# A fused Mamba-2 and feed-forward kernel on one core: the first norm done by quarters, ScalarE's first period in another order, and the residual of the last steps in pieces

### Which function is being tuned?

```python
x = x + layernorm(mamba2(layernorm(x)))
x = x + layernorm(ffn(layernorm(x)))

# mamba2: 128 heads of 64, state 128, 8 groups, conv of 4 taps, chunks of 128
gate, xBC, dt = split(h @ in_proj_w.T)
x, B, C = split(silu(conv(xBC)))
dt = clip(softplus(dt + dt_bias), 0.001, 100); dA = -dt * arange(1, 129)
cs = cumsum(dA) in each chunk
Y = (C B^T * exp(cs_l - cs_s) * tril) @ (x dt) + C @ carried_state * exp(cs) + x * D
out = rmsnorm_by_group(Y * silu(gate)) * norm_w @ out_proj_w.T

# ffn, 1376 hidden channels: each linear is x w^T + 2 (x a^T) b^T, rank 16
g = silu(lin1(x)) * lin3(x);  out = lin2(g)
```

### Which lines change?

It touches the two ends of the kernel and leaves periods 2 to 16 as they were.

- First norm: statistics and scale of the two halves of batch 0 are made one after the other; each quarter (128 tokens) is transposed into a bank of its own, and the step-size products of quarters 0 and 1 stand ahead of the transposes of quarters 2 and 3.
- First period: the 16 clamps of the first chunk's decays move from ScalarE to VectorE, behind its last taps; ScalarE's exponentials move behind the last SiLU.
- Period 1: the transposes, products with dt and scores of chunks 1 to 3 stand behind the first projection of their own step, where those of chunks 1 and 2 stood at the end of the step before; the softplus and the sums of batch 1's step sizes have other places.
- Last period: the residual is added quarter by quarter between the gate products; the middle norm moves later; the high parts of the second chunk's output stand ahead of its squares, and the sum of squares behind the product; GpSimd's norm scales have other places.
- Feed-forward block: the low-rank slice A of batch 1 is loaded one place sooner; in the last tile the low-rank part of w2 is made ahead of the hidden products. At the very end all four final adds stand behind both scales.

The diff, cut to its core:

```diff
@@ -92,10 +92,10 @@
             every += [("w1", b, o), ("w3", b, o), ("aux", b, o)]
             if (b, o) == (0, 0):
                 every.append(("B2", b, o))
+            if o + 1 == OT and b + 1 < BATCH:
+                every.append(("A", b + 1, 0))
             if o:
                 every.append(("w2", b, o - 1))
-        if b + 1 < BATCH:
-            every.append(("A", b + 1, 0))
         every.append(("w2", b, OT - 1))
     return every
...
+            def first_scale(half, eps_done, done):
+
+                at = slice(2 * half, 2 * half + 2)
+                pool.wait_ge(s_mv, 2 * half + 2)
+                pool.tensor_scalar(lnr[:, 0, at], mv[:, at, 1], EPS, None, ALU.add).then_inc(eps_done, 1)
+                pool.wait_ge(eps_done, 1)
+                pool.tensor_tensor(lnr[:, 1, at], lnr[:, 0, at], half_neg[:, 0:2], ALU.pow).then_inc(done, 1)
+
             pool.wait_ge(s_half, 1)
-            norm_scale(("in", 0))
+            first_scale(0, s_lne0, s_lnr0)
+            advance(("dt", 0, 0))
+            first_scale(1, s_lne, s_lnr)
...
@@ -580,9 +602,7 @@
                 for c in range(NC):
                     step(t, c)
             step(LAST, 0)
-            norm_scale(("attn", 0))
             step(LAST, 1)
-            norm_scale(("mid", 0))
             step(LAST, 2)
             step(LAST, 3)
...
@@ -691,7 +711,7 @@
                 for h in range(2):
                     part = pm[:, d, h * HH:(h + 1) * HH, :]
                     act.wait_ge(s_rel, 4 * pair(u, c) + 2 * h + 2)
-                    act.activation(part, part, ACT.Exp, scale=-1.0).then_inc(s_exp, 1)
+                    act.activation(part, part, ACT.Exp, scale=1.0 if (u, c) == (0, 0) else -1.0).then_inc(s_exp, 1)
...
@@ -751,21 +771,29 @@
                     second_sizes(t, c, n)
                 if not ring:
                     if a is not None:
-                        for n in (a, z):
-                            squares(w, n, 0)
-                            squares(w, n, 1)
+                        squares(w, a, 0)
+                        squares(w, a, 1)
+                        if t == LAST:
+                            y_high(w, z, 0)
+                            y_high(w, z, 1)
+                        squares(w, z, 0)
+                        squares(w, z, 1)
                     if v is not None and c == 0:
                         keep_b(v)
                     if follows is not None:
                         for q in range(4):
                             clamped(*follows, q)
-                if a is not None:
...
+                if (t, c) == (1, 0):
+                    softplus_exp(1)
                 if len(ring) <= 4 and follows is not None:
                     decays(*follows)
+                if (t, c) == (1, 0):
+                    softplus_log(1)
...
-            def softplus(b):
+            def part_high(j):
+
+                act.wait_ge(s_tr, j + 1)
+                act.copy(xT_h[:, 0, :, tok(j)], by_kt(bank[T_BANKS[j]])).then_inc(s_trh, 1)
...
+            def first_part(j):
+                act.wait_ge(s_less, 1 + j // 2)
+                act.activation(scratch(0, j), acc[:, 0, j, :], ACT.Identity, bias=less[:, j:j + 1], scale=lnr[:, 1, j:j + 1]).then_inc(s_xna, 1)
+
...
+            first_part(1)
+            advance(("dt", 0, 0))
+            part_high(0)
+            part_high(1)
+            first_part(3)
             advance(RING[0])
-            act.wait_ge(s_less, 1)
-            for j in (2, 3):
-                act.activation(scratch(0, j), acc[:, 0, j, :], ACT.Identity, bias=less[:, j:j + 1], scale=lnr[:, 1, j:j + 1]).then_inc(s_xna, 1)
-            for kt in range(KT):
-                token_high(("in", 0), kt, bank[T_BANKS[kt]])
+            part_high(2)
+            part_high(3)
             advance(RING[SW - 1])
...
             conv_silu(0, 2)
             tap_first(4)
-            clamped(0, 0, 0)
             tap_first(5)
-            clamped(0, 0, 1)
+            conv_silu(0, 3)
             tap_first(6)
-            clamped(0, 0, 2)
-            clamped(0, 0, 3)
-            decays(0, 0)
-            conv_silu(0, 3)
             conv_silu(0, 4)
             tap_first(7)
             conv_silu(0, 5)
             conv_silu(0, 6)
             conv_silu(0, 7)
+            decays(0, 0)
...
@@ -890,16 +926,17 @@
                 for o in range(OT):
                     if o + 1 < OT:
                         advance(("aux", b, o + 1))
+                    if n_tile[b, o] == BATCH * OT:
+                        advance(("w2", b, o))
                     hidden(b, o)
+                    advance(("w2", b, o))
                     if o + 1 == OT and b + 1 < BATCH:
-                        advance(("A", b + 1, 0))
                         low_high(b + 1)
-                    advance(("w2", b, o))
                     if b == 0 and o == T_MID1:
...
@@ -1046,7 +1083,7 @@
                 if v is not None:
                     if c == 0:
                         mask_base(v)
-                    if not ahead(c):
+                    if not ahead(t, c) and not behind(t, c):
                         with_dt(v, c)
                         scores(v, c)
...
@@ -1058,20 +1095,29 @@
                             gated(w, s[2])
                         advance(ahead_of(s))
                         seen += 1
+                        if seen == 1 and behind(t, c):
+                            with_dt(v, c)
+                            scores(v, c)
                         if seen == 2 and v is not None:
                             y_half(v, c, 0)
+                        if (t, c, seen) == (1, 1, len(ring)):
+                            keep_cumulative(1)
                         if seen == min(4, len(ring)) and v is not None:
                             y_half(v, c, 1)
                             state(v, c)
-                        if seen == min(5, len(ring)) and v is not None:
+                        if seen == min(5, len(ring)) and v is not None and ahead(t, c + 1):
                             with_dt(v, c + 1)
                             scores(v, c + 1)
                         extra(n)
                 else:
                     if len(ring) > 0:
                         taps(u, ring[0][2])
+                    if behind(t, c):
+                        with_dt(v, c)
+                        scores(v, c)
                     if w is not None:
                         reduced(w, O_AT[c][0])
+                    extra(0)
...
+            def first_clamps(half):
+
+                if half == 0:
+                    dve.wait_ge(s_cs[0], 16)
+                    dve.wait_ge(s_gs[0], 16)
+                for h in range(half * HH, (half + 1) * HH):
+                    last = dve.tensor_scalar(pm[:, 0, h, :], pm[:, 0, h, :], gs[:, 0, R_CS, h:h + 1], 0.0, ALU.subtract, ALU.min)
+                    if h % 4 == 3:
+                        last.then_inc(s_rel, 1)
...
+            def first_stats(half):
+                for j in (2 * half, 2 * half + 1):
+                    dve.bn_stats(stat[:, j, :], input_part(j)).then_inc(s_bn, 1)
+                for j in (2 * half, 2 * half + 1):
+                    dve.wait_ge(s_bn, j + 1)
+                    dve.bn_aggr(mv[:, j, :], stat[:, j, :]).then_inc(s_mv, 1)
...
+            def first_norm(half, scale, done):
+
+                at, j = slice(2 * half, 2 * half + 2), 2 * half
+                dve.wait_ge(scale, 1)
+                dve.scalar_tensor_tensor(less[:, at], mv[:, at, 0], -1.0, lnr[:, 1, at], op0=ALU.mult, op1=ALU.mult).then_inc(s_less, 1)
+                dve.tensor_scalar(scratch(0, j), acc[:, 0, j, :], mv[:, j, 0:1], lnr[:, 1, j:j + 1], ALU.subtract, ALU.mult).then_inc(done, 1)
...
-            stats(("in", 0), input_part)
-            first_norm()
-            for kt in range(KT):
-                token_low(("in", 0), kt, bank[T_BANKS[kt]])
+            first_stats(0)
+            first_norm(0, s_lnr0, s_xn0)
+            first_stats(1)
+            part_low(0)
+            first_norm(1, s_lnr, s_xn)
+            for j in range(1, NC):
+                part_low(j)
...
-            second_sizes = {(0, 0): step_sizes, (1, 0): step_clip, (1, 2): keep_cumulative}
+            for half in range(2):
+                first_clamps(half)
+            second_sizes = {(0, 0): step_sizes, (1, 0): step_clip}
...
-            def residual(b):
-                dve.wait_ge(s_xres[b], 16 * NC)
-                dve.wait_ge(s_xn, NORMS["attn", b])
-                for j in range(NC):
-                    last = dve.tensor_tensor(acc[:, b, j, :], acc[:, b, j, :], x_ch[:, 1 + b, j, :], ALU.add)
-                last.then_inc(s_x1, 1)
+            def residual(b, j):
+                if j == 0:
+                    dve.wait_ge(s_xres[b], 16 * NC)
+                    dve.wait_ge(s_xn, NORMS["attn", b])
+                dve.tensor_tensor(acc[:, b, j, :], acc[:, b, j, :], x_ch[:, 1 + b, j, :], ALU.add).then_inc(s_x1, 1)
...
             def tail1(n):
```

(142 more changed lines are left out.)

4 lines of the change are left out of this document (1 added, 3 removed).

### Where does the old version spend its time?

How to read it: one execution, slowest core, us unless ns; L and a number is a source line. 1 busy time by engine, 2 the same in 40 slices (tenths; PEclk the granted TensorE clock), 3 DMA queues, 4 the chain that set the end, 5 groups by cost and what they waited for, 6 DMA issues and landing times.

```text
span 1886.3 us, 27985 instructions
## 1 busy us (share of the span) xinstructions
PE 1808.1 (96%) x9906; PEld 1466.1 (78%) x9906; DVE 1377.9 (73%) x2141; ACT 1304.6 (69%) x2532; POOL 789.2 (42%) x611
## 2 busy tenths in 40 slices
PE   6878999999999999999999999999999998899998
PEld 5657888888878888787878788888888876678786
DVE  4678877887778778887788787868787877635432
ACT  4878777796868676867788687767877775243343
POOL 2322525353434343444444343434353524446453
PEclk9999999999999999999999999999999999899999
DMA  3336433343334333534352326343533342224252
GB/s 121 136 107 196 124 118 101 123 134 112 94 124 148 107 121 101 170 101 127 101 164 85 125 75 175 93 135 93 167 105 122 105 158 82 69 74 123 77 162 67
DMA packets 134105, 222.68 MB, mean 118 GB/s; under 512 B 11600, under 2 KB 65616, under 8 KB 125520
## 3 DMA queue, kind: packets, MB, share of 16 engines
q1 hardware_dynamic: 133968, 220.91, 37.9%
HBM read 215.62 MB, written 5.24 MB: 117 GB/s over the span
## 4 chain that ended last, share of the span: by engine, by line
PE 77%; ACT 11%; DVE 4%; issue 3%; DMA 2%; POOL 2%; SPq 1%; ACTq 0%; DVEq 0%; POOLq 0%
PE bank L1364 21%; PE bank L1366 20%; PE bank L1365 20%; PE bank L1421 5%; ACT pm L686 5%; PE bank L1431 4%; PE bank L1403 3%; PE bank L1413 3%; DMA raw<-w_stream 2%; ACT sg L716 1%; ACT sw_h L617 1%; ACT L672 1%; POOL yT_l L510 1%; ACT x_ch L667 1%; DVE x_ch L919 1%
## 5 line engine op out<-in xcount | busy, mean ns | idle before, releaser
L473 POOL TENSOR_TENSOR sw_l<-raw,sw_h 128x512 fp32r<-128x512 f32 x334 | 435.7, 1310 | 799.6 <-ACT sw_h L617 799.3
L1364 PE MATMUL bank<-xT_h,sw_h 128*128 128x512 f32 x1336 | 545.2, 408 | 3.2 <-ACT x_ch L795 2.0
L1366 PE MATMUL bank<-xT_l,sw_h 128*128 128x512 f32 x1336 | 523.1, 392 | 0.0
L1365 PE MATMUL bank<-xT_h,sw_l 128*128 128x512 f32 x1336 | 522.6, 391 | 0.0
L919 DVE SCALAR_TENSOR_TENSOR x_ch<-bank,cpar,x_ch 128x511 f32<-128x511 f32 (+2 forms) x384 | 286.8, 748 | 114.1 <-ACT x_ch L667 105.0
L686 ACT ACTIVATE pm<-pm,gs 128x128 f32<-128x128 f32 x1024 | 320.2, 394 | 0.0
L1364 PEld LDWEIGHTS bank<-xT_h,sw_h 128*128 128x128 f32 x1336 | 252.6, 189 | 65.5 <-issue 13.3
L1365 PEld LDWEIGHTS bank<-xT_h,sw_l 128*128 128x128 f32 x1336 | 252.7, 189 | 55.8 <-issue 6.9
L1366 PEld LDWEIGHTS bank<-xT_l,sw_h 128*128 128x128 f32 x1336 | 252.2, 189 | 55.0
L1364 PE MATMUL bank<-wo_h,yT_h 128*128 128x512 f32 x600 | 242.9, 405 | 16.8 <-POOL yT_l L510 12.8
L1366 PE MATMUL bank<-wo_l,yT_h 128*128 128x512 f32 x600 | 235.8, 393 | 0.0
(11 more groups left out here) (119 smaller groups left out, 2551.5 us busy)
## 6 DMA issues: line engine op xcount, KB each, us to landing
raw<-w_stream SPq DMA_DIRECT2D x352, 256.0 KB, 4.9
pm<-css SPq DMA_DIRECT2D x64, 1024.0 KB, 4.9
ebc<-ecs SPq DMA_DIRECT2D x96, 256.0 KB, 4.9
raw<-f_stream SPq DMA_DIRECT2D x91, 256.0 KB, 2.8
acc<-x_in SPq DMA_DIRECT2D x8, 256.0 KB, 4.8
gsd<-acc SPq DMA_DIRECT2D x2, 1024.0 KB, 4.9
gs<-gsd SPq DMA_DIRECT2D x16, 128.0 KB, 4.6
x_ch<-x_in SPq DMA_DIRECT2D x8, 256.0 KB, 5.5
```

Of the source, the lines that this page charges most:

```text
L473: pool.tensor_tensor(sw_l[:, d, :], src, sw_h[:, d, :].bitcast(fp32), ALU.subtract).then_inc(s_lo, 1)
L1364: pe.matmul(to, lh, rh, start=first, stop=False)
L1365: pe.matmul(to, ll, rh, start=False, stop=False)
L1366: return pe.matmul(to, lh, rl, start=False, stop=last)
```

### How long did it take before?

| | |
|---|---|
| time, median of 3 | 1889.59 us (1888.58 to 1889.63) |
| the profiled execution's own time | 1888.1 us, span 1886.3 us |
| TensorE matmul busy (PE) | 1808.1 us, 96% of the span |
| VectorE (DVE) | 1377.9 us, 73% |
| ScalarE (ACT) | 1304.6 us, 69% |
| GpSimd (POOL) | 789.2 us, 42% |
| mean granted TensorE clock | 0.99 |

### Did it help?

Run time went down by 0.93%.

The changed kernel takes 1870.4 us (median of 4, 1869.77 to 1872.89) against 1889.09 us for the kernel before beside it: a ratio of 0.9907, 95% interval 0.9891 to 0.9923. The profiled execution has a span of 1869.0 us, against 1886.3 us. TensorE's matmul time is the same in total (1808.2 us against 1808.1 us), so the 17.3 us between the two spans are, in total, idle time of TensorE: 78.2 us before, 60.8 us after.

A forecast was written before the change was run, and what follows sets the result against it. The prediction took TensorE to bound the kernel, busy in 1808.1 of 1886.3 us. Its terms, 4 + 4 + 5 + 5 + 2 = 20 us off 1889.6, gave 1870 us, range 1859 to 1881.

The forecast's parts named there:

- premise: Whole kernel: the change can win only from the 78 us in which TensorE stands idle, most of it at the two ends.
- The start: First norm: by quarters, first-half products run while the second half is normed and transposed; 4 us gained.
- The first period: First period: the transposes' 4.4 us wait for ScalarE's last SiLUs, behind its clamps, should go; all 4 us gained.
- Period 1: Period 1: moved transposes, scores and sums cut waits, the largest 5.9 us for the carried state; 5 us, least certain.
- the way to the other side: Period 1: scores right ahead of their product could wait some 3 us more per step, ending near 1894 us; slower 0.05.
- The last units: Last period: of 10.4 us waiting for low parts of the output and sums of squares, 5 us gained.
- the feed-forward block: Feed-forward block: of the 3.8 us that the late low part of w2 costs, 2 us gained.

### Why was the prediction right in its time and wrong in one of its terms?

The main cause of the gain is idle time of TensorE that left both ends of the kernel. The kernel went from 1889.09 to 1870.4 us, and TensorE's idle time from 78.2 to 60.8 us. Start and first period together save 12.4 us in the trace, the last units (the stretch from the first gate product of unit 14 to the feed-forward block) 6.8 us and the feed-forward block 3.7 us: 22.9 us, of which 16.3 us are idle time and 6.6 us are matmuls that ran at full instead of half clock. Period 1 gives 5.6 us back, through matmuls at half clock, so matmul time stays at 1808 us in total only by a balance. The forecast of 1870 us was met to 0.4 us, and that is luck: it was the sum of four terms that were too small and one with the wrong sign. Its premise that the change can win only from TensorE's idle time does not hold either, as the 6.6 us show.

**The start was put at 4 us and gave 6.2.** By quarters the first step-size product starts at 10.30 us instead of 18.98 us, because nothing waits any more for the statistics of the second half. The forecast counted only the wait for the second half of the input (2.02 us) and the one ahead of the products (2.55 us). It left out that the products of two quarters now run while the other two are normed, cast and turned: idle time of the start fell from 15.33 to 8.87 us. What is left of it is 7.66 us, and it ends with the transfer of the constants that the transposes need, no longer with the norm.

**The first period was put at 4 us and gave 6.3.** The waits for the last SiLUs, 0.91 and 3.53 us, are gone as forecast; idle time there fell from 4.44 us to nothing. The rest, 1.8 us of matmul time, is the clock: the kernel before ran at half clock from 72.11 to 78.94 us, around and behind the wait of 3.53 us, and no trace of the changed start has a fall there. This is the row of the kernel before:

```profile
75.98 1.09 PE L1403 MATMUL bank<-cf,x_ch 128*128 128x128 f32 x4 [3.53 <-ACT x_ch L672]
```

The 16 clamps that VectorE took over, 3.21 us, left TensorE no idle time in this period. With the first norm and the first period alone changed, the kernel took 1877.1 us against 1887.1 us, and its trace is 12.8 us ahead at the first gate product of the last unit, so nothing behind swallows this gain. The size is less sure than the sign: the same code of the start came to the second projection at 63.32 to 68.19 us in seven traces, 80.61 us in the one trace of the kernel before.

**Period 1 was put at 5 us of gain and lost 5.6 us. This is the step that failed.** In period 1 the second unit is projected while the first is scanned. The forecast counted waits that the new order would take away, above all 5.9 us for the carried state. That wait did go, to 0.2 us, but others came: 6.5 us for the scores, 4.2 us ahead of the sums of the step sizes, and 5.7 instead of 2.8 us ahead of the products with the carried state. So idle time went only from 21.55 to 20.77 us. The timeline of the changed kernel shows the new one. VectorE waits 4.92 us for ScalarE's first tap, then makes the products with dt and the scores (the first of the two halves is done at 91.61 us), and TensorE, which needs the scores at once, waits 4.74 us:

```profile
86.97 2.32 DVE L956 SCALAR_TENSOR_TENSOR x_ch<-bank,cpar,x_ch 128x511 f32<-128x511 f32 x3 [4.92 <-ACT x_ch L687]
...
90.40 3.42 DVE L1001 TENSOR_TENSOR pm<-pm,cb 128x1024 f32<-128x1024 f32 x2
...
91.71 1.98 PE L1495 MATMUL bank<-pm,xdt 128*64 128x128 f32 x16 [4.74 <-issue]
```

A second trace of the same code has this wait at 4.73 us. With the softplus and the sums of the step sizes put back it is 4.58 us, and with the transposes and scores put back it is gone. That is the way to the other side that the forecast named (scores right ahead of the product that needs them), though at 4.74 us for the second chunk and 0.62 and 1.13 us for the other two, not 3 us at each.

What made period 1 longer is the clock, for which the forecast had no term. For the same matmuls TensorE was busy 66.65 us against 60.26 us before, 6.4 us more; less the 0.8 us of idle that is the 5.6 us. TensorE worked 20.5 us there at half clock, against 6.2 us before, and work at half clock took longer: 16 score products 1.98 us behind that wait and 1.09 us at full clock. If half of the time at half clock is lost, the estimate is (20.5 - 6.2) / 2 = 7.2 us for the 6.4 us measured. The Trainium skill, page "TensorE: Matmul & The Clock Gate", section "Terms", puts the penalty of throttled time at about that time times one minus the granted share, which with half granted is half of it. Taken over the whole stretches at half clock, waits included (6.8 us before, 23.9 us after), this gives an estimate of 8.5 us; so the trace agrees better where matmul time alone is taken.

Most of the lost time goes with the new order, not with one execution: a second trace of the same code again showed 23.9 us granted half of the clock, and a period of 86.0 us. Behind the changed start the old order took 82.8 and 83.3 us in two traces, against 81.8 us in the kernel before, so by these traces 2.7 to 4.6 of the 5.6 us go with the order. With the old order of transposes and scores put back the period took 82.7 us, with the softplus and the sums put back 85.6 us, with both 83.3 us, at nearly equal idle time (20.7, 22.6 and 22.9 us). By these single traces most of that comes from moving the transposes and scores. In the timed runs it is less clear. With the transposes and scores put back the kernel took 0.9883 (0.9868 to 0.9898) of the kernel before; with both parts put back 0.9902 (0.9890 to 0.9915), and unaltered, beside other runs of the kernel before, 0.9907 (0.9891 to 0.9923) and 0.9897 (0.9881 to 0.9914). The intervals overlap, so a faster kernel than the unaltered one is likely for the first and not shown for the second.

Which of the waits makes the clock fall stays open. With all of period 1 put back there is a wait of 5.25 us, longer than any in this period of the changed kernel, and yet only 6.8 us are granted half of the clock:

```profile
84.08 1.11 PE L1474 MATMUL bank<-cf,x_ch 128*128 128x128 f32 x4 [5.25 <-DVE st L1036]
```

Extra matmuls in three of the waits took 4.9 us of idle away and left 20.4 us at half clock, in a period of 89.1 us.

**The last units were put at 5 us and gave 6.8; the feed-forward block at 2, and gave 3.7.** The mechanism is the forecast's: the waits for low parts of the output went from 7.1 to 2.6 us, those for the sums of squares (3.3 us) left the list, and those for the low part of w2, a feed-forward weight, went from 3.8 to 1.0 us. Before, the statistics of the middle norm stood ahead of VectorE's last gate products, so ScalarE's cast waited 5.54 us and TensorE 5.46 us for the low part behind it. This is the timeline of the kernel before:

```profile
1632.97 2.46 DVE L1093 BATCH_NORM_STATS2 stat<-acc 128x6 f32<-128x512 f32 x4
...
1635.62 1.25 DVE L1007 TENSOR_TENSOR x_ch<-bank,x_ch 128x512 f32<-128x512 f32 x2
...
1636.91 0.62 ACT L707 CAST yT_h<-x_ch 128x512 fp32r<-128x512 f32 x1 [5.54 <-DVE x_ch L1007]
...
1638.92 0.79 PE L1364 MATMUL bank<-wo_h,yT_h 128*128 128x512 f32 x1 [5.46 <-POOL yT_l L510]
```

After, the last gate product comes first and the statistics follow it, and TensorE waits 0.69 us:

```profile
1623.82 0.69 DVE L1044 TENSOR_TENSOR x_ch<-bank,x_ch 128x512 f32<-128x512 f32 x1 [1.34 <-ACT bank L696]
...
1625.15 2.48 DVE L1139 BATCH_NORM_STATS2 stat<-acc 128x6 f32<-128x512 f32 x4
...
1626.59 0.50 PE L1438 MATMUL bank<-wo_h,yT_h 128*128 128x512 f32 x1 [0.69 <-POOL yT_l L518]
```

Part of the gain went into two new waits of 2.0 and 2.2 us for the accumulated output, so idle time fell by 3.4 us in the last units. The terms were too small because they counted idle alone: 9.8 us of matmul time at half clock became 3.4 us, and TensorE's busy time fell by 3.4 us; in the feed-forward block 3.4 us became none, and busy time fell by 1.6 us beside 2.0 us of idle. The same goes for the first period, where 8.6 us became 5.3 us. Four traces with the new order have 135.1 to 137.0 us for the last units, two with the old order 143.4 and 144.1 us, so this gain does not hang on one execution. The single moves within the last units and the feed-forward block were not tried alone.

### What carries over to other kernels?

On an engine that is busy 96% of the time, cost a gap twice: the idle time in the row, and the matmul time that the granted clock adds behind it, which here came to 6.4 us in one stage where idle time hardly moved (half of the matmul time at half clock estimated it at 7.2 us). Cut both traces at the same work and set length, idle and granted clock side by side for each stage; a total that agrees can hide a stage with the wrong sign. Before a batch of work on another engine (here the statistics of a norm, 2.5 us), look for short operations behind it that the bounding engine waits for, and put those first. Give an operand that another engine makes some distance ahead of the product that needs it: with the scores right in front of their product, period 1 was 3.3 and 4.8 us longer in two traces than in the one with the earlier place, though the timed runs don't separate the two orders for certain.

### What did the runs show of the hardware that was not expected?

The time at which TensorE's clock first rises differs between executions of the same code. Seven traces have the changed start, and in all of them TensorE makes its first step-size product at 9.72 to 10.37 us and from there on stands still for 0.55 us at most until the end of the first period; yet the clock records begin, at full clock, at 28.45, 27.04, 27.03, 25.80, 25.68, 24.93 and 17.37 us. Up to that time a 128x128 matmul takes 0.41 us, behind it 0.27 us. The second projection (the start of period 1) follows nearly in the same order, at 68.19, 67.58, 67.60, 66.87, 66.88, 66.30 and 63.32 us: between the first and the last, 11.1 us more of half clock cost 4.9 us. The kernel before rose at 34.57 us in its one trace. So 1 or 2 us between two single traces of this kernel may be this alone.

The fall of TensorE's clock doesn't follow the longest wait. A wait of 5.25 us in one order came with 6.8 us at half clock in all of period 1, and a longest wait of 4.74 us in another order with 23.9 us, in two traces each of either order of this period. The last units kept full clock in one trace of the changed kernel and ran 3.4 us at half in the other, by the same code.

Executions of one kernel differed by more than the granted mean clock tells: with the first norm and first period alone changed, seven runs lay between 1872.63 and 1885.13 us at mean clocks between 0.989 and 0.995. The mean clock leaves out the time ahead of the first record, so a late first rise does not show in it; by the 4.9 us above that could be a part of these 12.5 us, as an estimate, and not all. What else differed in them no trace here shows, as only one execution of each was profiled.
